# Value products of two head groups in one bank, 16 rows apart, in an attention and mixture-of-experts kernel

### What is the reference?

```python
scores = einsum('bhqd,bhkd->bhqk', q, k) / sqrt(8)
att = relu(scores) * causal
att = att / (sum(att, -1) + 1e-9)
ctx = einsum('bhqk,bhkd->bhqd', att, v)      # 16 heads x 8 columns
out = ctx.transpose(0, 2, 1, 3).reshape(b, s, 128) @ wo.T + bo
```

### What does the change do?

Groups 0 and 1, and groups 2 and 3, form a pair that shares the bank `O`. Each head's block of `VONE` grows from 9 to 25 columns: an even group has values and ones in columns 0 to 8, an odd group in columns 16 to 24, and the rest is zero. All matmuls of a pair accumulate into the same 25 rows per head. The copy to `OSB`, the transposes into `LC`, the sums and the reciprocals then come twice per sequence; the multiplication into `CTX` still takes four instructions, now two behind one another. The places move: `save` from 7 to 12, `by_token` and `den` from 9 to 14, `rden` from 10 to 15, `ctx` from 11 to 16, and the pairs stand 10 slots apart where groups stood 5 apart. The add that writes `VONE` from `LA` becomes four adds, and at the start `VONE` is zeroed whole.

```diff
+BESIDE = 16
-        VONE = pair("VONE", [P, TILES, NH, DH + 1])
+        VONE = pair("VONE", [P, TILES, NH, BESIDE + DH + 1])
-        DEN, RDEN = sb("DEN", [P, TILES, 4]), sb("RDEN", [P, TILES, 4])
+        DEN, RDEN = sb("DEN", [P, TILES, 8]), sb("RDEN", [P, TILES, 8])
...
-                        nc.vector.memset(VONE[i][:, :, :, DH:DH + 1], 1.0).then_inc(setup_dve, 1)
+                        nc.vector.memset(VONE[i][:, :, :, :], 0.0).then_inc(v_zeroed, 1)
+                        dve.wait_ge(v_zeroed, i + 1)
+                        heads = VONE[i][:, :, :, :].rearrange("p t (g a i) w -> p (t g) a i w", a=2, i=4)
+                        nc.vector.memset(heads[:, :, 0, :, DH], 1.0)
+                        nc.vector.memset(heads[:, :, 1, :, BESIDE + DH], 1.0).then_inc(setup_dve, 1)
...
-            def context(b, hg, step):
+            def context(b, pair, step):
-                lc = LC[:, :].rearrange("p (t h r) -> p t h r", t=TILES, h=4)
+                lc = LC[:, :].rearrange("p (t h r) -> p t h r", t=TILES, r=BESIDE)
                 if step == 0:
-                    dve.wait_ge(ot_done, 4 * b.n + hg + 1)
+                    dve.wait_ge(ot_done, 2 * b.n + pair + 1)
...
-                dst = CTX[:, :, 4 * DH * hg:4 * DH * (hg + 1)].rearrange("p t (h c) -> p t h c", h=4)
-                if hg == 0:
+                if pair == 0:
                     after(dve, ct_done, b.n)
-                nc.vector.tensor_tensor(dst, lc[:, :, :, 0:DH],
-                                        RDEN[:, :, :].unsqueeze(3).to_broadcast([P, TILES, 4, DH]),
-                                        ALU.mult).then_inc(ctx_ready, 1)
+                for a in range(2):
+                    at = 4 * DH * (2 * pair + a)
+                    last = nc.vector.tensor_tensor(
+                        CTX[:, :, at:at + 4 * DH].rearrange("p t (h c) -> p t h c", h=4), lc[:, :, a::2, 0:DH],
+                        RDEN[:, :, a::2].unsqueeze(3).to_broadcast([P, TILES, 4, DH]), ALU.mult)
+                last.then_inc(ctx_ready, 1)
...
-                        nc.vector.tensor_tensor(
-                            VONE[c.par][:, :, :, 0:DH], LA[:, :].rearrange("p (t h c) -> p t h c", t=TILES, h=NH),
-                            BV[:, :].rearrange("p (h c) -> p h c", h=NH).unsqueeze(1).to_broadcast(
-                                [P, TILES, NH, DH]), ALU.add).then_inc(v_ready, 1)
+                        for hg in range(4):
+                            own = slice(BESIDE * (hg % 2), BESIDE * (hg % 2) + DH)
+                            mine = slice(4 * DH * hg, 4 * DH * (hg + 1))
+                            added = nc.vector.tensor_tensor(
+                                VONE[c.par][:, :, 4 * hg:4 * hg + 4, own],
+                                tiles(LA)[:, :, mine].rearrange("p t (h c) -> p t h c", h=4),
+                                BV[:, mine].rearrange("p (h c) -> p h c", h=4).unsqueeze(1).to_broadcast(
+                                    [P, TILES, 4, DH]), ALU.add)
+                        added.then_inc(v_ready, 1)
...
-            def save_context(b, hg):
-                act.wait_ge(pv_done, 4 * b.n + hg + 1)
-                after(act, ot_done, 4 * b.n + hg)
+            def save_context(b, pair):
+                act.wait_ge(pv_done, 4 * b.n + 2 * pair + 2)
+                after(act, ot_done, 2 * b.n + pair)
                 nc.scalar.copy(OSB[:, :], O[:, :]).then_inc(o_saved, 1)
...
-            LC_USERS.update({f"by_token_{hg}": (ctx_ready, 4, hg + 1) for hg in range(4)})
+            LC_USERS.update({f"by_token_{pair}": (ctx_ready, 2, pair + 1) for pair in range(2)})
...
-                    after(pe, o_saved, 4 * b.n + hg)
+                    if hg % 2 == 0:
+                        after(pe, o_saved, 2 * b.n + hg // 2)
...
-                    last = nc.tensor.matmul(O[32 * i:32 * i + DH + 1, key * P:SEQ], VONE[b.par][:, key, 4 * hg + i, :],
-                                            att, start=key == 0, stop=key == 2)
+                    last = nc.tensor.matmul(O[32 * i:32 * i + BESIDE + DH + 1, key * P:SEQ], VONE[b.par][:, key, 4 * hg + i, :],
+                                            att, start=key == 0 and hg % 2 == 0, stop=key == 2 and hg % 2 == 1)
...
-            def context_by_token(b, hg):
-                pe.wait_ge(o_saved, 4 * b.n + hg + 1)
-                bank_read(LC_USERS, f"by_token_{hg}", b)
+            def context_by_token(b, pair):
+                pe.wait_ge(o_saved, 2 * b.n + pair + 1)
+                bank_read(LC_USERS, f"by_token_{pair}", b)
                 transposes(LC, lambda t: OSB[:, t * P:(t + 1) * P]).then_inc(ot_done, 1)
```

More of the change, by code:

```diff
@@ L53 @@
 LN_EPS, SUM_EPS = 1e-5, 1e-9
-PE_AT = {"t1": -17, "sf": -15, "t2": -10, "q": -9, "k": -7, "v": 1, "pv": (5, 6, 7, 7), "by_token": 9, "ct": 28, "wo": 29, "t3": 35, "ff1": (36, 37, 38, 39), "ff2": (41, 42, 43, 44), "t4": 52, "logits": 54, "counts": 66}
-ACT_AT = {"n1T": -17, "n2T": -10, "q_out": -9, "k_out": -7, "q_part2": -8, "k_part2": -6, "save": 7, "ctT": 28, "n3T": 35, "h1": (36, 37, 38, 39), "x2T": 52, "exp": 60}
-DVE_AT = {"stats0": -22, "aggr0": -21, "norm0": -18, "x1": -15, "stats1": -14, "aggr1": -13, "norm1": -11, "q_rest": -9, "k_rest": -7, "v_out": 1, "den": 9, "rden": 10, "ctx": 11, "xm": 29, "stats2": 30, "aggr2": 31, "norm2": 33, "xf": 44, "stats3": 45, "aggr3": 46, "norm3": 49, "lg": 54, "group_max": 55, "group_top": 56, "group_four": 57, "group_mark": 58, "group_left": 59, "masked": 60, "top": 61, "top_four": 62, "top_mark": 63, "sel": 64, "weight_sum": 65, "row": 66, "pos": 66, "carry": 67, "slots8": 67, "idx": 68}
+PE_AT = {"t1": -17, "sf": -15, "t2": -10, "q": -9, "k": -7, "v": 1, "pv": (5, 6, 7, 7), "by_token": 14, "ct": 28, "wo": 29, "t3": 35, "ff1": (36, 37, 38, 39), "ff2": (41, 42, 43, 44), "t4": 52, "logits": 54, "counts": 66}
+ACT_AT = {"n1T": -17, "n2T": -10, "q_out": -9, "k_out": -7, "q_part2": -8, "k_part2": -6, "save": 12, "ctT": 28, "n3T": 35, "h1": (36, 37, 38, 39), "x2T": 52, "exp": 60}
+DVE_AT = {"stats0": -22, "aggr0": -21, "norm0": -18, "x1": -15, "stats1": -14, "aggr1": -13, "norm1": -11, "q_rest": -9, "k_rest": -7, "v_out": 1, "den": 14, "rden": 15, "ctx": 16, "xm": 29, "stats2": 30, "aggr2": 31, "norm2": 33, "xf": 44, "stats3": 45, "aggr3": 46, "norm3": 49, "lg": 54, "group_max": 55, "group_top": 56, "group_four": 57, "group_mark": 58, "group_left": 59, "masked": 60, "top": 61, "top_four": 62, "top_mark": 63, "sel": 64, "weight_sum": 65, "row": 66, "pos": 66, "carry": 67, "slots8": 67, "idx": 68}
 POOL_AT = {"rstd0": -21, "xsf": -20, "rstd1": -12, "x1b": -8, "xfb": -8, "q_less2": -7, "k_less2": -5, "rstd2": 31, "xs": 31, "rstd3": 47, "row": 68, "scatter": (69, 70, 73, 74, 75, 75, 77, 77, 78, 78, 80, 81, 82, 83, 84, 85)}
@@ L225, in build @@
         setup_pool, setup_dve, setup_act = sem("setup_pool"), sem("setup_dve"), sem("setup_act")
+        v_zeroed = sem("v_zeroed")
         stacks_zeroed, sfw_ready, qk_weights = sem("stacks_zeroed"), sem("sfw_ready"), sem("qk_weights")
@@ L763, in iteration @@
                         after(dve, pv_done, 4 * (c.n - 1))
-                        nc.vector.tensor_tensor(
-                            VONE[c.par][:, :, :, 0:DH], LA[:, :].rearrange("p (t h c) -> p t h c", t=TILES, h=NH),
-                            BV[:, :].rearrange("p (h c) -> p h c", h=NH).unsqueeze(1).to_broadcast(
-                                [P, TILES, NH, DH]), ALU.add).then_inc(v_ready, 1)
+                        for hg in range(4):
[7 more added lines that the diff above has]
+                        added.then_inc(v_ready, 1)
                         owed, last = owed or last is not None, None
                     for step, name in enumerate(("den", "rden", "ctx")):
-                        for hg in range(4):
-                            if q := due(b, s, DVE_AT[name] + 5 * hg):
-                                owed, last = owed or last is not None, context(q, hg, step)
+                        for pair in range(2):
+                            if q := due(b, s, DVE_AT[name] + 10 * pair):
+                                owed, last = owed or last is not None, context(q, pair, step)
                     if d := due(b, s, DVE_AT["xm"]):
@@ L1064, in iteration @@
                         last.then_inc(ex_ready, 1)
-                    for hg in range(4):
-                        if q := due(b, s, ACT_AT["save"] + 5 * hg):
-                            save_context(q, hg)
+                    for pair in range(2):
+                        if q := due(b, s, ACT_AT["save"] + 10 * pair):
+                            save_context(q, pair)
             run_sequences(iteration)
@@ L1115, in start_of @@
                 if user.startswith("by_token"):
-                    return PE_AT["by_token"] + 5 * int(user[-1])
+                    return PE_AT["by_token"] + 10 * int(user[-1])
                 at = PE_AT[user.split("_")[0]]
@@ L1210, in iteration @@
                                 context(q, hg, key)
```

(10 more changed lines are left out.)

### What does the profiler show before the change?

One profiled execution on the slowest core, in us unless ns is written; L12 is line 12 of the kernel. 1 busy time (PEld: TensorE's weight loads), 2 busy tenths in 40 slices (PEclk: granted clock), 3 DMA queues, 4 the chain that ended last, 5 costly groups with the idle time before them and its releaser, 6 DMA issues.

```text
span 1226.5 us, 23488 instructions
## 1 busy us (share of the span) xinstructions
PE 1012.0 (83%) x7800; PEld 583.9 (48%) x7800; DVE 754.3 (62%) x2719; ACT 502.9 (41%) x820; POOL 786.9 (64%) x888
## 2 busy tenths in 40 slices
PE   2568889798889988998899851999988978888696
PEld 1223444344445444443454431677656656665342
DVE  5546777777887788777877732455534434343466
ACT  1345555535555555555455410333322322223007
POOL 3213327647766776677566667777777777777756
PEclk9989999989999999999999965899998988899798
DMA  2677768934543444354344223774644654452595
GB/s 76 156 185 187 200 170 216 208 94 138 145 117 116 144 140 115 117 150 140 91 129 145 76 66 106 231 218 155 202 138 143 184 166 137 136 165 76 201 367 202
DMA packets 220004, 188.43 MB, mean 154 GB/s; under 512 B 19952, under 2 KB 194160, under 8 KB 219888
## 3 DMA queue, kind: packets, MB, share of 16 engines
q1 hardware_dynamic: 120560, 101.11, 28.5%
q10 hardware_dynamic: 76800, 43.59, 13.8%
q0 software_dynamic: 22528, 42.24, 10.5%
HBM read 63.59 MB, written 98.11 MB: 132 GB/s over the span
## 4 chain that ended last, share of the span: by engine, by line
PE 31%; POOL 21%; issue 16%; DVE 15%; ACT 8%; DMA 5%; SPq 2%; ACTq 1%; DVEq 0%; POOLq 0%
POOL y L546 16%; PE O L1193 7%; DVE ATT L633 3%; PE SC L1161 3%; PE LB L1270 3%; DVE NORM_C L616 2%; POOL slots L478 2%; PE SC L1321 2%; DVE STATS L605 2%; DMA y<-OUTB,IDS 2%; DMA KS<-KP 2%; ACT ATT L980 2%; PE LA L1134 2%; ACT ATT L983 2%; SPq L362 2%
## 5 line engine op out<-in xcount | busy, mean ns | idle before, releaser
L546 POOL DMA_INDIRECT y<-OUTB,IDS x320 | 306.5, 958 | 99.2 <-issue 93.6
L478 POOL DMA_INDIRECT slots<-ROWS,IDX x256 | 250.9, 980 | 76.6 <-issue 76.3
L1193 PE MATMUL O<-ATT,VONE 128*9 128x512 f32 (+3 forms) x2048 | 178.6, 444 | 13.6 <-ACT ATT L983 12.5
L633 DVE SCALAR_TENSOR_TENSOR ATT<-SC,CAUSAL 128x512 f32<-128x512 f32 x256 | 163.5, 679 | 31.7 <-PE SC L1161 31.7
L980 ACT ACTIVATE ATT<-SC 128x1024 f32<-128x1024 f32 x128 | 131.3, 1026 | 91.1 <-PE SC L1161 88.3
L1161 PE MATMUL SC<-QS,KS 64*128 64x128 bf16 (+1 forms) x2048 | 128.7, 236 | 39.1 <-DMA KS<-KP 19.6
L1086 ACT ACTIVATE SH<-SC 128x256 f32<-128x256 f32 (+1 forms) x128 | 62.8, 490 | 206.9 <-PE LA L1322 123.4
L458 POOL TENSOR_TENSOR VE<-MV,EPS 128x4 f32<-128x4 f32 x64 | 13.1, 204 | 209.3 <-DVE MV L610 209.0
L1161 PEld LDWEIGHTS SC<-QS,KS 64*128 64x128 bf16 x2048 | 59.0, 95 | 163.9 <-issue 77.9
L1330 PEld LDWEIGHTS LC<-W,HT 128*128 128x128 f32 x384 | 58.0, 211 | 69.6 <-DVE HT L911 45.6
L911 DVE TENSOR_TENSOR HT<-SH,LB 128x512 f32<-128x512 f32 x64 | 35.3, 552 | 88.6 <-PE LC L1330 63.0
(11 more groups left out here) (220 smaller groups left out, 1883.5 us busy)
## 6 DMA issues: line engine op xcount, KB each, us to landing
LIST<-slots SPq DMA_DIRECT2D x32, 810.0 KB
slots<-FILL ACTq DMA_DIRECT2D x64, 324.0 KB, 4.9
y<-FILL ACTq DMA_DIRECT2D x32, 512.0 KB
QS<-QP SPq DMA_DIRECT2D x96, 128.0 KB
KS<-KP SPq DMA_DIRECT2D x96, 128.0 KB
YA<-y SPq DMA_DIRECT2D x8, 1024.0 KB, 10.8
W<-in_w_dram SPq DMA_DIRECT2D x96, 64.0 KB
slots<-FILL ACTq DMA_DIRECT2D x32, 162.0 KB
```

The lines of the kernel that those rows point to most:

```text
L478: pool.indirect_dma_start(out=slots[:, :], out_offset=bass.IndirectOffsetOnAxis(ap=IDX[f.par][:, tile, k:k + 1], axis=0), in_=ROWS[f.par][ ...
L546: pool.indirect_dma_start(out=y4[:, :], out_offset=bass.IndirectOffsetOnAxis(ap=IDS[q][:, tile:tile + 1], axis=0), in_=OUTB[q][:, tile, :] ...
L633: last = nc.vector.scalar_tensor_tensor(out=att_diagonal(hg, side, h), in0=SC[:, 2 * (s % 2) + side, :].rearrange("p (k q) -> p k q", k=TI ...
L1193: last = nc.tensor.matmul(O[32 * i:32 * i + DH + 1, key * P:SEQ], VONE[b.par][:, key, 4 * hg + i, :], att, start=key == 0, stop=key == 2)
```

### How long did it take before?

| | |
|---|---|
| time, median of 3 runs (lowest to highest) | 1223.87 us (1220.71 to 1227.97) |
| the profiled execution: time, span | 1229.04 us, 1226.5 us |
| PE, DVE, ACT, POOL busy, share of the span | 83%, 62%, 41%, 64% |
| PE busy from 250 to 650 us, per 100 us | 89.54, 88.33, 90.62, 88.19 |
| weight loads (PEld) busy in the same stretches | 49.74, 45.05, 48.70, 46.38 |
| granted clock in the same stretches | 0.98, 1.00, 1.00, 0.98 |

### What happened to the run time?

New time over old: 0.9962, so close to no change.

| | before | after |
|---|---|---|
| median of 21 runs | 1225.42 us | 1222.25 us |
| lowest | 1220.34 us | 1214.82 us |

The ratio of after to before is 0.9962, 95% interval 0.9950 to 0.9975: 0.38% faster, some 4.7 us.

The account below looks back on a forecast made before the run. No single engine bounds it: a chain of waits hops between PE, ACT and DVE, about 41.4 us per sequence. Gains of 0.5 and 0.2 us less costs, net about 0.6, times 16 about 10 us, less zeroing: 1215 us, range 1204 to 1227.

Parts of the forecast that it names:

- zeroing VONE: At the kernel's start: clearing the whole of VONE costs 1 or 2 us once.
- The copy in slot 17: ACT runs it between relus the next value product waits for; removing it, with the PE transposes behind, saves 0.5 us per sequence.
- The wait of t4: Slot 12: 0.92 us idle until CTX's multiplication leaves LC; mostly swallowed at t3's wait for NORM_D, 0.2 us per sequence kept.
- Wider weight loads: Value products on PE: loads wider than nine columns (89 ns) may cost up to 0.1 us per sequence.
- The four adds into VONE: On DVE: one add of 0.69 us becomes four taking up to 1.12 us, costing 0.1 to 0.4 us more per sequence.
- the products into CTX: On DVE: one multiplication leaves slot 1 and one comes to slot 6, counted as even.
- Net about 0.6 us per sequence: Sum of gains and costs per sequence: about 0.6 us saved, times 16 about 10 us.
- The rival named in the forecast: DVE bounds slots 1 to 9, costing 0.5 us; copies' gain dies in NORM_D's wait; near 1232 us; slower given 0.10.

### Why the prediction missed: the sum, and the clock

The change made the kernel 0.38% faster (interval 0.25% to 0.50%, some 4.7 us), and the main cause is the removal of two of the four ACT copies of O to OSB per sequence: with two such copies alone put back the kernel took 1.0042 times the time before instead of 0.9962, and an undisturbed sequence (one in which TensorE's granted clock stays at 1.00) went from 40.75 to 41.30 us, more than the 41.2 us of before. About 10 us had been forecast, less 1 or 2 us for zeroing VONE: 1215 us.

- **The copy in slot 17, forecast at 0.5 us a sequence: right.** The stretch from the second ff1 product to the value product of the fourth group fell from 3.66 to 3.17 us. The removed transposes of OSB count too: with them alone put back the stretch was 3.49 us, the sequence 40.98 us and the ratio to before 0.9997. ACT and PE end nearly level there, so neither removal would have brought the full amount by itself.
- **The wait of t4 (transposes in slot 12) for the bank LC, forecast as mostly swallowed at t3 (transposes of NORM_D in slot 15), with 0.2 us kept as DVE's own relief: right in kind, a little low.** t4 starts 0.89 us earlier and t3 waits 1.44 us instead of 0.90. (Undisturbed sequences of the kernel before have 0.75 us of the wait of t4, not the 0.92 that the forecast went by.) The stretch from t2, the transposes of NORM_C in slot 10, to t3 became 0.31 us shorter, because DVE begins NORM_D 6.21 us behind t2 instead of 6.54; with the copies or the transposes put back it stayed at 11.16 or 11.17 us, so it does not hang on those.
- **Wider weight loads, up to 0.1 us: right.** With only the width added to the kernel before, it took 1.0010 times as long (0.9996 to 1.0025), and a sequence 0.07 us more. That run zeroes VONE as well, forecast at 1 or 2 us; sixteen times 0.07 us are 1.1 of the 1.2 us that the run took more, so within its interval nothing is left for it.
- **The four adds into VONE, 0.1 to 0.4 us, and the products into CTX, called even: netted right, placed wrong.** The adds occupy 0.88 us of the chain instead of 0.69, and the product that left slot 1 pays for that (from the add into VONE to the transposes t1 it is 3.54 us in both). So nothing was left to pay for the second product in slot 6: the stretch from the add of X in slot 5 to the transposes t2 in slot 10 grew from 8.40 to 8.70 us. With that product left out it was 8.49 us.
- **The step that failed first: "Net about 0.6 us per sequence".** The forecast's own terms, 0.5 and 0.2 less 0.1 to 0.4 for the adds and up to 0.1 for the loads, give 0.2 to 0.6 us, and it took the upper end. Measured on undisturbed sequences it is 0.45 us, 7 us over sixteen instead of 10.
- **The step that failed next: TensorE's clock had no term.** Of those 7 us the runs show 4.7. Behind a wait of 1.11 us the granted clock fell from 1.00 to 0.50, eight matmuls took 2.07 us instead of 1.15, and three of ten sequences became 0.83 us longer. With transposes of the identity added in that wait and in the one at t3, no sequence of ten was more than 0.14 us above the lowest, the undisturbed sequence stayed at 40.74 us, and the kernel took 0.9928 times the time before: 0.72% gained where the change alone gains 0.38%.

How much of the missing 2.5 us is the clock stays open. In the two traces compared, the kernel before loses as much to such falls in ten sequences (2.8 us) as the changed one (2.5 us), and it has the same 1.11 us wait; that the change made the falls more frequent is therefore not shown there. What speaks for it is an estimate from the other runs, sixteen times the change of the undisturbed sequence against the time: with the transposes put back 3.7 us should have been gained and 0.4 were, with the copies put back some 1.5 us should have been lost and 5.2 were, and with the waits filled 7.5 us should have been gained and 8.8 were. The mean granted clock of these kernels' executions goes the same way: 0.944, 0.941 and 0.947, and 0.946 for the kernel before on that chip. The kernel before with its waits filled was not run, so it is not known whether it would gain as much.

The rival named in the forecast was that DVE bounds slots 1 to 9 with a full 0.5 us and that the copies' gain dies at t3. Its first half occurred in small, 0.30 us from the add of X to t2; its second did not, as the 0.49 us of the copies and transposes lie behind t3 and were kept.

### What carries over to other kernels?

Cut the undisturbed period of a software pipeline into stretches between fixed marks, before and after; differences of 0.05 us then had a place here, and the terms of a forecast can be added up stretch by stretch, which also shows an addition that does not come out. Then compare the sum with the time: here 7 us of shorter sequences came out as 4.7. A removed piece on one engine pays only down to the next engine that ends level with it: of 0.49 us, 0.32 were lost again when only the transposes came back on PE. On a PE that is nearly full but waits in places, look at the granted clock behind each wait, and try filling the wait with spare matmuls before concluding that a saving was worthless; here that brought the gain from 0.38% to 0.72%.

### What was not expected of the hardware?

Added PE work made a kernel faster: two sets of four transposes per sequence, about 0.6 us each, that compute nothing, and yet the ratio to before went from 0.9962 to 0.9928. And removed DVE work made one slower: one product of 0.28 us less per sequence brought the undisturbed sequence from 40.75 to 40.53 us and the ratio from 0.9962 to 1.0048, and seven of ten sequences of the profiled execution were longer than that, where the changed kernel has three; the granted clock of its executions is 0.932 on average, against 0.946 of the kernel before. In the one execution of the changed kernel that is shown, the falls come in a fixed rhythm, every fourth sequence (41.58, 40.76, 40.75, 40.75, 41.58 us). That a few hundredths of a microsecond in the period may decide how often they come is a guess from this and not shown.
